# Column maxima of a SmoothQuant layer by TensorE transposes and bank reductions

**Profiler page.** How to read it: one execution, slowest core, us unless ns; L and a number is a source line. 1 busy time by engine, 2 the same in 40 slices (tenths; PEclk the granted TensorE clock), 3 DMA queues, 4 the chain that set the end, 5 groups by cost and what they waited for, 6 DMA issues and landing times.

```text
span 676.2 us, 11455 instructions
## 1 busy us (share of the span) xinstructions
PE 485.5 (72%) x2166; PEld 338.2 (50%) x2167; DVE 358.9 (53%) x940; ACT 305.0 (45%) x596; POOL 290.3 (43%) x262
## 2 busy tenths in 40 slices
PE   0335476458557557146599699999999999899992
PEld 0223444436534536034375466666666666565671
DVE  3485778888796671899232344344433343243430
ACT  0145285267166343046253455445555445345541
POOL 7031534525146221200343555655655554455563
PEclk9998678659567655559699999999999999999997
DMA  7039231014004003000268799999999998989874
GB/s 253 0 129 329 70 125 63 0 49 172 0 0 151 9 4 125 4 0 0 68 151 196 175 248 260 245 249 276 273 252 252 249 258 207 235 203 241 191 126 77
DMA packets 57453, 100.02 MB, mean 148 GB/s; under 512 B 9120, under 2 KB 27552, under 8 KB 57440
## 3 DMA queue, kind: packets, MB, share of 16 engines
q1 hardware_dynamic: 41648, 61.16, 27.8%
q0 software_dynamic: 15792, 38.71, 27.5%
HBM read 72.83 MB, written 27.02 MB: 148 GB/s over the span
## 4 chain that ended last, share of the span: by engine, by line
PE 34%; DVE 18%; DMA 18%; issue 11%; ACT 8%; POOL 6%; POOLq 2%; DVEq 1%; ACTq 1%
DMA out_rows<-f_grid,tok_out 14%; PE pH L920 13%; DMA got<-rows,tok_now 3%; PE pB L822 3%; PE pT L908 3%; POOL b_grid L465 2%; PE pT L791 2%; DVE rmax L1056 2%; DVE f_cmax L1014 2%; ACT f_grid L612 2%; ACT f_qT L628 2%; PE pB L936 1%; PE pB L941 1%; PE pB L939 1%; PE pB L942 1%
## 5 line engine op out<-in xcount | busy, mean ns | idle before, releaser
L920 PE MATMUL pH<-wgu,f_grid 128*128 x552 | 193.2, 493 | 0.3
L554 POOL DMA_INDIRECT out_rows<-f_grid,tok_out x68 | 113.4, 1668 | 58.1 <-ACT f_grid L726 35.2
L920 PEld LDWEIGHTS pH<-wgu,f_grid 128*128 128x128 f32 x552 | 100.0, 191 | 60.3 <-issue 5.6
L541 POOL DMA_INDIRECT got<-rows,tok_now x71 | 70.7, 996 | 99.1 <-PE pT L908 63.3
L1321 DVE TENSOR_TENSOR hT_low<-pA,hT_high 128x256 fp32r<-128x256 f32 x68 | 28.9, 425 | 107.3 <-ACT hT_high L714 107.3
L1315 DVE TENSOR_TENSOR f_grid<-f_grid,pH 128x192 f32<-128x192 f32 x69 | 24.5, 354 | 70.6 <-ACT f_grid L718 68.9
L908 PE MATMUL pT<-ident,got 128*128 128x128 f32 x284 | 44.2, 279 | 16.0 <-DMA got<-rows,tok_now 11.0
L726 ACT ACTIVATE f_grid<-pB,wt 128x512 f32<-128x512 f32 x68 | 46.8, 688 | 19.2 <-PE pB L942 19.0
L908 PEld LDWEIGHTS pT<-ident,got 128*128 128x128 f32 x284 | 34.9, 142 | 29.6 <-DMA got<-rows,tok_now 14.0
L718 ACT ACTIVATE f_grid<-pH 128x192 f32<-128x192 f32 x69 | 22.6, 327 | 59.6 <-PE pH L920 59.4
L724 ACT ACTIVATE tok_out<-tok_i 128x1 int32 x68 | 13.6, 201 | 77.9 <-DMA out_rows<-f_grid,tok_out 66.2
(11 more groups left out here) (208 smaller groups left out, 1009.7 us busy)
## 6 DMA issues: line engine op xcount, KB each, us to landing
wgu<-in_L_ffn_gate_up_proj SPq DMA_DIRECT2D x128, 192.0 KB
wd<-in_L_ffn_down_proj SPq DMA_DIRECT2D x32, 256.0 KB
wd<-in_L_ffn_down_proj SPq DMA_DIRECT2D x64, 128.0 KB
x_in<-in_x SPq DMA_DIRECT2D x4, 1024.0 KB, 5.7
w_in<-in_fside_BxS2xS SPq DMA_DIRECT2D x4, 1024.0 KB, 5.5
out_rows<-b_prod SPq DMA_DIRECT2D x4, 1024.0 KB, 4.3
rows<-x2n SPq DMA_DIRECT2D x4, 1024.0 KB, 4.2
w_in<-in_ctx SPq DMA_DIRECT2D x4, 512.0 KB, 4.1
```

The costliest lines, as they stand in the source:

```text
L541: pool.indirect_dma_start(out=got[q][:], out_offset=None, in_=rows, in_offset=bass.IndirectOffsetOnAxis(ap=tok_now[q][:, 0:1], axis=0)).th ...
L554: pool.indirect_dma_start(out=out, out_offset=bass.IndirectOffsetOnAxis(ap=tok_out[q][:, 0:1], axis=0), in_=yy[q], in_offset=None, compute ...
L920: mm = nc.tensor.matmul(pH[q][:, 0:GU], gT[q][:, c, :], wgu[:, bass.ds(slot, 1), c, :], start=(c == 0), stop=(c == DC - 1))
```

**Timings so far.**

| what | value |
|---|---|
| time before, median of 3 (lowest, highest) | 676.0 us (673.56, 677.34) |
| profiled execution: its own time, its span | 677.89 us, 676.2 us |
| busy, share of the span: TensorE matmul, VectorE, ScalarE, GpSimd | 72%, 53%, 45%, 43% |
| stretch 100 to 142 us: VectorE busy, TensorE matmul busy, granted clock | 35.99 us, 24.14 us, 0.72 |
| stretch 142 to 200 us: VectorE busy, TensorE matmul busy, granted clock | 49.03 us, 36.84 us, 0.65 |
| first to second combine in the loop (start of the sums at 140.21 and 197.56 us) | 57.35 us |

**Task.**

```python
x = x + tanh(g_xattn) * expert(layernorm(x), fside, ctx)   # expert: two linears with silu(gate)*up between
x = x + tanh(g_ffn)   * moe(layernorm(x))                  # router: logits, softmax, top 8 of 32

def smooth_quant_linear(x, w):
    amax_x = max(abs(x), axis=0)                 # per column
    amax_w = max(abs(w), axis=0)
    s  = max(sqrt(max(amax_x, EPS) / max(amax_w, EPS)), EPS)
    xs, ws = x / s, w * s
    x_scale = max(max(abs(xs), axis=-1), EPS) / 127   # per row
    w_scale = max(max(abs(ws), axis=-1), EPS) / 127
    return round(xs / x_scale) @ round(ws / w_scale).T * x_scale * w_scale.T
```

**Patch.** The strided reductions and the tiles `cmax` go. TensorE transposes the entries themselves, one chunk of 128 columns of all four row tiles into one bank of 128x512, and VectorE reduces the whole bank to one column of `am`. Two banks alternate; the weights' chunks come first, then the activations'. In the loop TensorE does this, and spreads the back scales, ahead of the logits; ScalarE copies the back scales ahead of its part of the logits; VectorE makes the router's choice after the back scaling and not before it.

```diff
 front.lines = [pA[0], pA[1]];  back.lines = [pT[0], pT[1]]          # new
...
 # TensorE
-            def column_maxima(v, b):
-                pe.wait_ge(v.cmax_ready, 2 * b + 2)
-                for g in range(2):
+            def columns_across(v, b):
+
+                for g in (1, 0):
                     for c in range(v.chunks):
-                        at = (c if v is front else g * v.chunks + c) * P
-                        mm = nc.tensor.transpose(v.bank[g][:, at:at + P], v.cmax[:, g, c * P:(c + 1) * P], ident[:])
-                mm.then_inc(v.cmaxT_ready, 1)
+                        k = (1 - g) * v.chunks + c
+                        if k == 0:
+                            pe.wait_ge(v.w_loaded, 16 * b + 16)
+                        if k == v.chunks:
+                            pe.wait_ge(v.x_ready, TT * b + TT)
+                        if k >= 2:
+                            pe.wait_ge(v.lines_used, 2 * v.chunks * b + k - 1)
+                        elif v is front and k == 1 and not (isinstance(b, int) and b == 0):
+                            pe.wait_ge(front.product_used, TT * b + 2)
+                        for t in range(TT):
+                            entries = v.w_in[:, t, c * P:(c + 1) * P] if g == 1 else v.grid[:, 0, t, c * P:(c + 1) * P]
+                            mm = nc.tensor.transpose(v.lines[k % 2][:, t * P:(t + 1) * P], entries, ident[:])
+                        mm.then_inc(v.lines_ready, 1)
...
                 products(front, b + 1)
+                if not last:
+                    columns_across(front, b + 2)
+                columns_across(back, b + 1)
+                column_scales(back, b + 1)
                 logits(b)
-                if not last:
-                    column_maxima(front, b + 2)
-                column_maxima(back, b + 1)
-                column_scales(back, b + 1)
                 if not last:
                     column_scales(front, b + 2)
...
 # VectorE
-            def weight_maxima(v, b):
-                dve.wait_ge(v.w_loaded, 16 * b + 16)
-                nc.vector.tensor_reduce(v.cmax[:, 1, :], v.w_in[:].rearrange("p t d -> p d t"), AX.X, ALU.max,
-                                        apply_absolute_value=True).then_inc(v.cmax_ready, 1)
-
-            def activation_maxima(v, b):
-                dve.wait_ge(v.x_ready, TT * b + TT)
-                nc.vector.tensor_reduce(v.cmax[:, 0, :], v.grid[:, 0].rearrange("p t d -> p d t"), AX.X, ALU.max,
-                                        apply_absolute_value=True).then_inc(v.cmax_ready, 1)
+            def maxima(v, b):
+
+                for g in (1, 0):
+                    for c in range(v.chunks):
+                        k = (1 - g) * v.chunks + c
+                        dve.wait_ge(v.lines_ready, 2 * v.chunks * b + k + 1)
+                        nc.vector.tensor_reduce(v.am[:, g, c:c + 1], v.lines[k % 2][:], AX.X, ALU.max,
+                                                apply_absolute_value=True).then_inc(v.lines_used, 1)
...
             statistics(front, 0)
-            weight_maxima(front, 0)
             mean_over_std(front, 0)
-            activation_maxima(front, 0)
+            maxima(front, 0)
...
-                if not last:
-                    dequantise(front, b + 1)
-                    activation_maxima(front, b + 2)
-                    weight_maxima(front, b + 2)
-                    weight_maxima(back, b + 1)
-                    column_ratio(front, b + 2)
-                else:
-                    dequantise(front, b + 1)
-                    weight_maxima(back, b + 1)
-                activation_maxima(back, b + 1)
+                dequantise(front, b + 1)
+                if not last:
+                    maxima(front, b + 2)
+                    column_ratio(front, b + 2)
+                maxima(back, b + 1)
                 column_ratio(back, b + 1)
                 column_scale(back, b + 1)
                 if not last:
                     column_scale(front, b + 2)
-                choose(b)
                 scale_x(back, b + 1)
                 row_scales(back, b + 1)
+                choose(b)
...
 # ScalarE
                 silu_gate_half(b + 1)
+                copy_s(back, b + 1)
                 tokens_across(b)
                 exponentials(b)
-                copy_s(back, b + 1)
```

More of the change, by code:

```diff
@@ L28 @@
 P = 128
-STEPS_PER_PASS = 68
+STEPS_PER_PASS = 65
 ALU = mybir.AluOpType
@@ L88, in build @@
         front.w_in = sb("w1_in", [P, DC, D])
-        front.cmax = sb("f_cmax", [P, 2, D])
         front.grid = sb("f_grid", [P, 2, TT, D])
@@ L97, in build @@
         back.w_in = sb("w2_in", [P, DC, I])
-        back.cmax = sb("b_cmax", [P, 2, I])
         back.grid = sb("b_grid", [P, 2, TT, I])
@@ L238, in build @@
         back.stage = [pB[1], pH[1]]
+        front.lines = [pA[0], pA[1]]
+        back.lines = [pT[0], pT[1]]
         back.out = [pH[1], pH[0]]
@@ L252, in build @@
             v.x_ready = sem(f"{side}_x_ready")
-            v.cmax_ready = sem(f"{side}_cmax_ready")
-            v.cmaxT_ready = sem(f"{side}_cmaxT_ready")
+            v.lines_ready = sem(f"{side}_lines_ready")
+            v.lines_used = sem(f"{side}_lines_used")
             v.ratio_ready = sem(f"{side}_ratio_ready")
@@ L824, in logits @@
                 mm.then_inc(logits_ready, 1)
-            column_maxima(front, 0)
+            columns_across(front, 0)
             column_scales(front, 0)
@@ L830, in _ @@
             products(front, 0)
-            column_maxima(front, 1)
-            column_maxima(back, 0)
+            columns_across(front, 1)
+            columns_across(back, 0)
             column_scales(back, 0)
@@ L1005, in mean_over_std @@
                                                op0=ALU.mult, op1=ALU.mult).then_inc(v.nmr_ready, 1)
-            def weight_maxima(v, b):
-                dve.wait_ge(v.w_loaded, 16 * b + 16)
-                nc.vector.tensor_reduce(v.cmax[:, 1, :], v.w_in[:].rearrange("p t d -> p d t"), AX.X, ALU.max,
-                                        apply_absolute_value=True).then_inc(v.cmax_ready, 1)
-            def activation_maxima(v, b):
-                dve.wait_ge(v.x_ready, TT * b + TT)
-                nc.vector.tensor_reduce(v.cmax[:, 0, :], v.grid[:, 0].rearrange("p t d -> p d t"), AX.X, ALU.max,
-                                        apply_absolute_value=True).then_inc(v.cmax_ready, 1)
-            def column_ratio(v, b):
[L1018 to L1021, removed]
-                else:
-                    step(nc.vector.tensor_reduce(v.am[:].rearrange("p g c -> p (g c)"), v.bank[0][:].rearrange("p (c t) -> p c t", t=P),
-                                                 AX.X, ALU.max))
-                settle()
+            def maxima(v, b):
[5 more added lines that the diff above has]
+                                                apply_absolute_value=True).then_inc(v.lines_used, 1)
+            def column_ratio(v, b):
+                dve.wait_ge(v.lines_used, 2 * v.chunks * b + 2 * v.chunks)
+                dve.sem_inc(passed, 1)
                 step(nc.vector.tensor_scalar(v.am[:], v.am[:], EPS_Q, None, ALU.max))
@@ L1149, in _ @@
             mean_over_std(front, 1)
-            weight_maxima(front, 1)
-            weight_maxima(back, 0)
             dequantise(front, 0)
-            activation_maxima(front, 1)
+            maxima(front, 1)
             column_ratio(front, 1)
-            activation_maxima(back, 0)
+            maxima(back, 0)
             column_ratio(back, 0)
```

**Effect.** The kernel now needs 1.1% less time.

| | before | after |
|---|---|---|
| median of 20 runs (lowest, highest) | 676.33 us (673.56, 680.6) | 671.33 us (664.1, 674.84) |
| profiled execution: its own time, its span | 677.89 us, 676.2 us | 674.25 us, 672.5 us |
| ratio after to before, 95% interval | | 0.9894 (0.9872 to 0.9915) |

The changed kernel spreads over 10 us. Its profiled execution took 674.25 us, 2.9 more than the median, so it is read by stages and not by its end.

What follows compares the result with a forecast made beforehand. No engine full in the first 280 us; a chain over VectorE, TensorE, ScalarE and GpSimd sets the end. Start -6.2, loop +9, sum +3 us, some high-clock logits take back 1: 678 us, no change, range 667 to 687.

Steps and rivals of the forecast that it cites:

- The start, forecast at 6.2 us: Ahead of the loop: first batch saves about 4.5 us, second maxima 1.7 us; the forecast sum counts -6.2 us.
- 4.5 and 1.7 had been forecast: Ahead of the loop: 4.5 us from earlier mean factor (2.2 us) with cheaper maxima in the first batch; 1.7 us from second maxima.
- The loop: Loop passes: logits at the low clock delay front scales, choice, exponentials and rounding; passes lose 3, 2 and 4 us, 9 together.
- some 5 us forward: Loop maxima: last front dequantisation to back ratio takes about 10 us instead of 15.2, 5 us earlier.
- 3 and 2 were forecast: First and second loop passes: losses of 3 and 2 us, with logits queued behind the back scales at the low clock.
- the last 4, where the exponentials hold the rounding: Last loop pass: a loss of 4 us, because ScalarE's exponentials delay the rounding of the back entries.
- -6.2 + 9 = +2.8 us: Whole kernel: 6.2 us saved at the start against 9 us lost in the loop, given as +3 us.
- the logits at the high clock as the way to 665 us: Loop logits: at the high clock throughout, a batch takes 6.6 us instead of 10.6 and the kernel 665 us; no chance given.
- allowed 1 us for the rest: Loop logits: some of them at the high clock take back 1 us of the forecast loss.

**Why the prediction was wrong.**

**The cause of the measured outcome.** The kernel is faster because of what it does ahead of the loop; the loop passes in sum gave nothing, and in the profiled execution they lost 1.8 us. With the new maxima ahead of the loop alone the kernel took 669.41 us against 676.12 us before (ratio 0.9895, 0.9817 to 0.9973), as much as the whole change gained (0.9894), and in its trace the lead of 6.4 us with which it enters the loop is still 6.38 us at the last logits. Ahead of the loop the activation maxima of the kernel before stand in the chain of waits, with nothing to hide them, so what is saved there is time (start us, duration us; L1014 is their strided reduction):

```profile
20.80 3.63 DVE f_cmax L1014
...
60.17 3.59 DVE f_cmax L1014
...
67.72 1.81 DVE b_cmax L1014
```

In the changed kernel the lead is 6.73 us. Of it 4.5 us come from the first batch; exchanging the mean factor and the weights' strided maximum in the old kernel, and nothing else, brought that batch's ratio 1.85 us forward, so the other 2.7 are the bank maxima. 1.9 us come from the next maxima, in front of the first pass, and the last 0.3 us between them and the loop. That a lead made ahead of the loop reaches the end whole is shown by the run with the new maxima there alone; the split of the 6.73 us is read in the traces.

**The start, forecast at 6.2 us, was right.** It was worked out from the mean factor's wait behind the strided weight maxima and from four transposes and one bank reduction for a chunk; 6.73 us were measured, 4.5 and 1.9 of them where 4.5 and 1.7 had been forecast.

**The loop was right in kind.** The forecast said that the maxima bring the back scales some 5 us forward, that the logits, now between the back and the front scales, run at the low clock after TensorE's gap, and that the front scales, the choice, the exponentials and the rounding queue behind them. In the first two passes this is what the trace shows: the back scales' ratio came 5.3 us sooner after the front dequantisation, TensorE had no instruction for some 3.4 us behind the maxima, the granted clock fell, and the back scales and logits took 12.3 and 12.0 us at 0.50 of full speed, the 1.2 GHz level. The passes lost 2.7 and 0.8 us where 3 and 2 were forecast. With the order alone changed, and the strided maxima kept, the kernel took 690.12 us against 676.12, so in the loop the cheaper maxima pay for the new order, and for about no more than that.

**The step that failed was the last pass: "the last 4, where the exponentials hold the rounding".** It won 1.8 us where a loss of 4 was forecast. That is 5.8 of the 7.8 us between the forecast sum, -6.2 + 9 = +2.8 us, and the measured -5.0; the smaller losses of the first two passes are 1.5 more, the start 0.5. TensorE's gap was there again, 3.3 us with the clock at 0.59, but the clock came back in the middle of the back scales and logits (0.76 over that stretch): these took 8.5 us, and the last 16 logit matmuls 1.93 us where 3.46 had been assumed. The rounding followed; after and before:

```profile
233.87 4.02 ACT L612 ACTIVATE b_grid<-b_grid,magic,rq 128x256 f32<-128x256 f32 x8
...
238.83 1.58 ACT L612 ACTIVATE b_grid<-b_grid,magic,rq 128x256 f32<-128x256 f32 x3 [4.79 <-DVE rq L1060]
```

Of these 4.96 us 3.18 are the lead that was left and 1.78 this pass. The forecast had named the logits at the high clock as the way to 665 us but gave the low one to every pass, and allowed 1 us for the rest. The clock is not the whole of the miss: from the back scales to the copy of the logits this pass took 8.44 us and the first pass, at the low level, 12.19, so with the low level here too the pass would by estimate have lost some 2 us, not 4. About 3.75 us of the miss are thus the clock, and 2 are the hold of the exponentials, which was put too high; the forecast does not say how its 4 us were added up. In the trace the last exponential starts at 233.75 us and the rounding 0.12 us behind it; in the first pass the copy of the front scales and a table load of ScalarE of 1.28 us stand between the two, and in this pass neither does.

**What the clock is worth here was measured by itself.** Twenty transposes that nothing reads, put into that gap in the first two passes of the changed kernel, held the clock at 1.00 through scales and logits, which then took 7.0 us instead of some 12, and the kernel took 660.28 us (ratio to before 0.9789, 0.971 to 0.9869) where the change without them took 671.33. The loop then gains too: its two full stretches last 6.4 us less each than in the changed kernel, and 3.6 and 5.6 us less than in the kernel before. So the low clock is what held the loop's gain back in these two passes. The Trainium skill, "TensorE: Matmul & The Clock Gate", Part 1, puts it as "the default state is throttled, and activity releases the throttle"; the trace agrees in that the clock fell to 0.50 after a stretch without instructions and stayed at 1.00 where that stretch was filled. The other half of that sentence the first two passes hardly show: there TensorE worked through the whole of the back scales and logits at 0.50.

**Open.** Why the clock came back in the middle of the last pass and not of the first two is not settled, nor how often it does so. One more trace shows the same: in the kernel with the added transposes, which has none in its last pass, the clock came back in that pass too (0.80 over its back scales and logits, 210.7 to 219.05 us). That the changed kernel's spread of 664 to 675 us comes from it is not shown: its five slowest runs have a mean granted clock of 0.854 to 0.857, but its fastest has 0.858. The old kernel was not run with its own TensorE gaps filled, so how much of the gain from the added transposes needs the new maxima is open. Whether the old order with the new maxima is slower than the change stays open as well: with the old order put back and the bank maxima kept, the kernel took 674.93 us, in two heaps of runs, 669 to 672 and 677 to 683.

**What to carry to other kernels.**

A change that trades one engine's time for another's pays whole where the relieved engine's work is itself what the rest waits for, as in this prologue (6.4 us kept to the end), and must be priced there on its own; in a steady loop, ask what is pushed back by the new order and at which clock it will run. An idle stretch of TensorE ahead of dependent small matmuls can cost more than the idle itself, as the 3.4 us here did (12 us of work instead of 7): look at the granted clock of the window behind it, and try to fill the gap. Where a pass's cost hangs on the clock, forecast each pass with a chance and not all with one level, and follow one event through all passes before reading the end.

**What the runs showed of the hardware.**

In the first pass of the changed kernel TensorE stayed at the low level while it was busy for 12.23 of 12.30 us with fp32 spreads, transposes and 32-column matmuls; with 20 transposes ahead of the same instructions it stayed at the high level for 7.0 us. Without them the level rose in the first pass at 128.0 us, after 16 us of work almost without a break, and in the last pass at 227.0 us, after 4 us: no run here shows what decides it.

fp32 transposes held the high level: from 100.0 to 108.4 us of the changed kernel they were TensorE's only instructions, and the granted clock was 1.00.

A VectorE operation on 8 elements per partition (the row scales' factor) took 1.18 us in the kernel before, at 80.48, 131.76 and 189.11 us, each time while GpSimd multiplied the front weights, and 0.17 us in the changed kernel, at 118.52 us, when GpSimd stood idle. The reciprocal right behind it took 0.20 us in both. The Trainium skill, "SBUF — State Buffer", Who interferes with whom, says that a `tensor_scalar` of VectorE in a two-port mode and a GpSimd operation exclude each other for a whole instruction; the durations agree with that, but no row tells the mode, and no run here tried it by itself.
